# Second layer of the expert choice turned and joined to the first; rounding of expert weights moved; 22 row and result tiles laid in dead buffers

### Which function is being tuned?

```python
# expert choice: 8 experts, k = 2368 // 8 = 296 rows each, hidden width 1024
scores = softmax(xf @ gate_w.T)
vals, idx = top_k(scores.T, k)
y = layernorm(xf[idx])                                     # (k, 8, 256)
h = gelu(einsum('knd,nfd->knf', y, fc1s) + b1s)
out = (einsum('knf,ndf->knd', h, fc2s) + b2s) * kept_w[..., None]
xf = xf.at[idx].add(out)
# retention: per image scores = Q K^T * decay; ret = scores @ V; group norm; gate; Wo
# top-2 of 8 experts by sigmoid scores, hidden width 192, and one shared expert
h = silu(xr @ Wg[e]) * (xr @ Wu[e]);  routed = (h @ Wd[e]) * w
out = shared.at[tok].add(routed)
```

### What was edited?

Three things. In the expert choice the second layer is computed with the output width on partitions and the 296 rows as columns, each hidden slice as soon as it is there, in between the first-layer products (the last two slices in the next step); the result is biased on ScalarE, transposed back and weighted. ScalarE makes all high parts and VectorE all low parts, slice by slice. The bias of the second layer comes with that of the first; the one-hot comparison is one instruction for several tiles.

In the retention stage ScalarE rounds the expert weights in groups 1 to 3 instead of 0 to 2. VectorE makes the low parts of both matrices: experts 0 to 3 in groups 2 and 3, the others in the drain (before, VectorE made one matrix and GpSimd the other).

In the top-2 stage the input tiles lie in `x3` and the result tiles in `h`, 22 of each.

```diff
+    ADDED = {3: (0,), 4: (1,), 5: (2,), 6: (3, 4), 7: (5,)}
+    LATE = {0: 6, 1: 7}
...
+            def added(e, par, j):
+                pe.wait_ge(h_low, NF * e + j + 1)
+                if j == 0:
+                    pe.wait_ge(oT_made, 2 * e)
+                    pe.wait_ge(b_out, 1)
+                for half, bank in enumerate(pO):
+                    cols = slice(half * P, (half + 1) * P)
+                    for n, (a, b) in enumerate(((0, 0), (1, 0), (0, 1))):
+                        mm = nc.tensor.matmul(bank[:, 0:CAP], fc2T[par][a][:, j, cols], hT[b][:, j, :],
+                                              start=(j == n == 0), stop=(j == NF - 1 and n == 2))
+                if j == NF - 1:
+                    mm.then_inc(o_done, 1)
+            def turn_back(e):
+                pe.wait_ge(oT_made, 2 * (e + 1))
+                pe.wait_ge(yt_out, 2 * (e + 1))
+                for j in range(NST):
+                    n = rows_in[j]
+                    for k in range(2):
+                        mm = nc.tensor.transpose(pY[j // 2][0:n, (j % 2) * D + k * P:(j % 2) * D + (k + 1) * P],
+                                                 oT[:, k, j * P:j * P + n], const.ident[:, :])
+                mm.then_inc(turned_back, 1)
             def step(pe, e, half, par):
...
-                for j in range(NST):
-                    waits = {(2, 0): lambda: pe.wait_ge(h_low, NF * (e + 1))} if j == 0 else {}
...
-                    mm = split_product(nc, pO[j // 2][:, (j % 2) * D:(j % 2 + 1) * D],
-                                       [([h[:, f, j * P:(j + 1) * P] for h in hT], [w[:, f, :] for w in fc2T[par]])
-                                        for f in range(NF)], waits, last=(1, 0))
...
+                    if there(e + 1):
+                        weight_transposes(e + 1, half + par, 1 - par, j)
+                    if there(e - 1) and j in LATE:
+                        added(e - 1, 1 - par, LATE[j])
+                    if there(e):
+                        for f in ADDED.get(j, ()):
+                            added(e, par, f)
+                    if there(e - 1) and j == 3:
+                        turn_back(e - 1)
+                    if there(e + 1) and j == 5:
+                        pe.wait_ge(ow_made, NST * e)
+                        row_transposes(e + 1, half + par, 1 - par)
                 if there(e + 2):
+                    pe.wait_ge(h_out, NF * (e + 1))
                     find_tokens(e + 2)
...
+                nc.vector.tensor_tensor(hot[:, t0:t1, :], every(iota_s[:, :], t1 - t0), spread(row_slots, P),
+                                        ALU.is_equal)
...
-    NIN = 8
-    NOW = 4
+    NIN = NT
+    NOW = NT
...
-    prepared = {0: range(0, 3), 1: range(3, 6), 2: range(6, NE)}
+    rounded = {1: range(0, 3), 2: range(3, 6), 3: range(6, NE)}
+    rest_kept = {2: range(0, 3), 3: range(3, 4)}
...
-                for e in prepared.get(g, ()):
+                for e in rounded.get(g, ()):
                     experts.make_high(act, e)
...
             act.wait_ge(tables_made, 1)
+            act.wait_ge(h4_kept, 32 * NG)
...
-                for e in prepared.get(g - 1, ()):
-                    low, whole, high = experts.low_of(pool, e, experts.d)
-                    nc.gpsimd.tensor_tensor(low, whole, high, ALU.subtract).then_inc(experts.d_low, 1)
...
+                if g == NG + 1:
+                    weight_rests(range(4, NE))
...
-                for e in prepared.get(g - 1, ()):
-                    low, whole, high = experts.low_of(dve, e, experts.gu)
-                    nc.vector.tensor_tensor(low, whole, high, ALU.subtract).then_inc(experts.gu_low, 1)
+                if g == NG:
+                    choose_first(t)
+                weight_rests(rest_kept.get(g, ()))
```

More of the change, by code:

```diff
@@ L947, in expert_choice @@
     hi = sb("hi", [R, NE * NT])
-    lo = sb("lo", [R, NE, NT])
+    lo = sb("lo", [R, NE, NT], BF16)
     iota_s = sb("iota_s", [R, P], BF16)
@@ L966, in expert_choice @@
     w_whole = [sb(f"w_whole{i}", [P, 4 * P]) for i in range(2)]
-    b1_rows = sb("b1_rows", [NE, F])
-    b1T = sb("b1T", [P, NF, NE])
-    b2 = [sb(f"b2_{i}", [P, D]) for i in range(2)]
+    b_rows = sb("b_rows", [NE, F + D])
+    bT = sb("bT", [P, NF + 2, NE])
     yg = [sb(f"yg{i}", [P, NST, YW]) for i in range(2)]
@@ L972, in expert_choice @@
     h_whole = [sb(f"h_whole{i}", [P, CAP]) for i in range(2)]
-    hT = two("hT", [P, NF, NST * P])
-    ob = sb("ob", [P, NST, D])
+    hT = two("hT", [P, NF, CAP])
+    oT = sb("oT", [P, 2, CAP])
+    kept = [sb(f"kept{i}", [P, NST]) for i in range(2)]
     ow = sb("ow", [P, NST, D])
@@ L993, in expert_choice @@
     w_here = [sem(f"w_here{i}") for i in range(2)]
-    b2_here = [sem(f"b2_here{i}") for i in range(2)]
-    b1_here, b1_done, b1_out = sem("b1_here"), sem("b1_done"), sem("b1_out")
+    b_here, b_done, b_out = sem("b_here"), sem("b_done"), sem("b_out")
     wt_done, wt_high, wt_out = sem("wt_done"), sem("wt_high"), sem("wt_out")
@@ L999, in expert_choice @@
     yt_done, yt_high, yt_out = sem("yt_done"), sem("yt_high"), sem("yt_out")
-    h_done, h_out, h_low = sem("h_done"), sem("h_out"), sem("h_low")
-    h_high = [sem(f"h_high{i}") for i in range(2)]
-    o_done, ob_made, ow_made = sem("o_done"), sem("ob_made"), sem("ow_made")
+    h_done, h_out, h_high, h_low = sem("h_done"), sem("h_out"), sem("h_high"), sem("h_low")
+    o_done, oT_made, turned_back, kept_made, ow_made = (
+        sem(n) for n in ("o_done", "oT_made", "turned_back", "kept_made", "ow_made"))
+    ADDED = {3: (0,), 4: (1,), 5: (2,), 6: (3, 4), 7: (5,)}
+    LATE = {0: 6, 1: 7}
     scattered = sem("scattered")
@@ L1011, in steps @@
                 step(eng, 2 * i + par, i, par)
-        for e in range(NE - 2, NE):
+        for e in range(NE - 2, NE + 1):
             step(eng, e, e // 2, e % 2)
     def there(e):
-        return not isinstance(e, int) or e < NE
+        return not isinstance(e, int) or 0 <= e < NE
     def weight_bank(par, n):
@@ L1036, in weights @@
                 sp.dma_start(fc2_rows[par][:, :, :], fc2_d[e]).then_inc(w_here[par], 16)
-            def bias2(e, par):
-                sp.dma_start(b2[par][:, :], b2s[bass.ds(e, 1), :].broadcast_to([P, D])).then_inc(b2_here[par], 16)
-            sp.dma_start(b1_rows[:, :], b1s).then_inc(b1_here, 16)
+            sp.dma_start(b_rows[:, 0:F], b1s).then_inc(b_here, 16)
+            sp.dma_start(b_rows[:, F:F + D], b2s).then_inc(b_here, 16)
             weights(0, 0)
-            bias2(0, 0)
             sp.wait_ge(w_here[0], 32)
             weights(1, 1)
-            bias2(1, 1)
             ready.load(sp)
@@ L1051, in _ @@
                     weights(2 * i + u + 2, u)
-                    sp.wait_ge(ob_made, 2 * (2 * i + u + 1))
-                    bias2(2 * i + u + 2, u)
         @block.gpsimd
@@ L1095, in gather @@
                     ).then_inc(y_here[par], 16)
-            for v in hT:
-                last = nc.gpsimd.memset(v[:, :, CAP:NST * P].bitcast(F32), 0.0)
-            last.then_inc(made, 1)
             ready.make_powers(pool, 0)
@@ L1123, in step @@
                     pool.wait_ge(yt_done, 2 * e)
-                    wait_alone(pool, const, ow_made, NST * e)
+                    wait_alone(pool, const, kept_made, e)
                     gather(e + 1, 1 - par)
@@ L1130, in step @@
                     route.make(pool)
-                if not isinstance(e, int) or e > 0:
+                if there(e - 1):
                     scatter(e - 1, 1 - par)
             steps(pool, step)
-            scatter(NE - 1, (NE - 1) % 2)
             pool.wait_ge(scattered, 16 * NST * NE)
@@ L1168, in _ @@
             pe.wait_ge(made, 4)
-            pe.wait_ge(b1_here, 16)
-            for j in range(NF):
-                mm = nc.tensor.transpose(pO[0][:, j * NE:(j + 1) * NE], b1_rows[:, j * P:(j + 1) * P],
+            pe.wait_ge(b_here, 32)
+            for j in range(NF + 2):
+                mm = nc.tensor.transpose(pO[0][:, j * NE:(j + 1) * NE], b_rows[:, j * P:(j + 1) * P],
                                          const.ident[0:NE, 0:NE])
-            mm.then_inc(b1_done, 1)
+            mm.then_inc(b_done, 1)
             for i in range(ROUNDS):
@@ L1212, in _ @@
             row_transposes(0, 0, 0)
-            pe.wait_ge(made, 5)
-            def step(pe, e, half, par):
-                def next_weights(n):
-                    if there(e + 1):
[L1218 to L1236, removed]
-                for j in range(NST):
-                    waits = {(2, 0): lambda: pe.wait_ge(h_low, NF * (e + 1))} if j == 0 else {}
-                    if j < 2:
-                        waits[1, 0] = lambda: next_weights((5, 7)[j])
-                    mm = split_product(nc, pO[j // 2][:, (j % 2) * D:(j % 2 + 1) * D],
-                                       [([h[:, f, j * P:(j + 1) * P] for h in hT], [w[:, f, :] for w in fc2T[par]])
-                                        for f in range(NF)], waits, last=(1, 0))
```

(140 more changed lines are left out.)

### What does the profiler show before the change?

One profiled execution on the slowest core, in us unless ns is written; L12 is line 12 of the kernel. 1 busy time (PEld: TensorE's weight loads), 2 busy tenths in 40 slices (PEclk: granted clock), 3 DMA queues, 4 the chain that ended last, 5 costly groups with the idle time before them and its releaser, 6 DMA issues. The chain is left out here.

```text
span 1067.8 us, 18985 instructions
## 1 busy us (share of the span) xinstructions
PE 818.2 (77%) x5754; PEld 724.4 (68%) x5754; DVE 680.5 (64%) x2022; ACT 361.8 (34%) x871; POOL 453.1 (42%) x443
## 2 busy tenths in 40 slices
PE   2789999999999964136999999248799964679980
PEld 2778898788888854025999988246577742568980
DVE  3378887888877853686877874026889865224440
ACT  3333333333333310033434542145344410334540
POOL 1012233432324322847533441214678867145642
PEclk7789999999999976556999999577899986689995
DMA  5200644466610000620334531670022212246654
GB/s 180 70 26 2 185 135 125 121 184 176 166 36 19 10 17 19 234 80 25 107 108 115 160 73 14 116 167 1 9 51 51 54 43 68 64 79 101 111 82 116
DMA packets 82214, 93.42 MB, mean 87 GB/s; under 512 B 12851, under 2 KB 76573, under 8 KB 82073
## 3 DMA queue, kind: packets, MB, share of 16 engines
q1 hardware_dynamic: 64089, 76.67, 25.1%
q0 software_dynamic: 18048, 15.81, 9.5%
HBM read 48.52 MB, written 46.27 MB: 89 GB/s over the span
## 5 line engine op out<-in xcount | busy, mean ns | idle before, releaser
L2222 POOL DMA_INDIRECT sum_rows<-r_ow,r_xg x44 | 67.9, 1543 | 77.8 <-ACT r_ow L2135 38.3
L661 POOL TENSOR_SCALAR ve<-mv 111x2 f32<-111x2 f32 x33 | 7.2, 219 | 157.6 <-DVE mv L710 156.4
L2156 POOL DMA_INDIRECT sent_rows<-r_x,r_slot x44 | 61.0, 1386 | 19.0 <-issue 19.0
L1092 POOL DMA_INDIRECT yg<-y_rows,to_gather x24 | 24.9, 1036 | 88.1 <-issue 87.2
L674 POOL TENSOR_TENSOR shared<-shared,sinv 111x444 f32<-111x444 f32 x33 | 30.8, 950 | 69.7 <-DVE sinv L757 69.7
L1277 ACT ACTIVATE h_whole<-c_h,b1T 128x296 f32<-128x296 f32 x64 | 32.3, 504 | 72.3 <-PE c_h L2478 72.0
L404 PE MATMUL a_o<-PT,Vbd 74*128 74x296 f32 x132 | 50.1, 463 | 8.3 <-DVE OT_low L767 7.1
L765 DVE CAST OT_high<-a_o 128x296 fp32r<-128x296 f32 x66 | 30.5, 462 | 35.0 <-PE a_o L404 35.0
L578 ACT ACTIVATE PT<-a_pt 74x296 f32<-74x296 f32 x66 | 27.1, 411 | 72.5 <-PE a_pt L397 72.5
L2442 DVE TENSOR_TENSOR r_xT_low<-r_bank,r_xT_high 128x256 fp32r<-128x256 f32 x44 | 18.7, 425 | 51.1 <-ACT r_xT_high L2116 51.0
L1116 POOL DMA_INDIRECT acc_rows<-ow,to_scatter x24 | 38.2, 1590 | 28.4 <-DVE ow L1474 21.7
(11 more groups left out here) (378 smaller groups left out, 2696.1 us busy)
## 6 DMA issues: line engine op xcount, KB each, us to landing
sent_rows<-blank SPq DMA_DIRECT2D x12, 1855.0 KB, 12.1
fc_rows<-in_L_ffn_fc1s_dram SPq DMA_DIRECT2D x8, 1024.0 KB
fc_rows<-in_L_ffn_fc2s_dram SPq DMA_DIRECT2D x8, 1024.0 KB
x_in<-in_x_dram SPq DMA_DIRECT2D x10, 648.0 KB
r_xg<-sent_rows SPq DMA_DIRECT2D x44, 132.5 KB, 2.3
out_dram<-sum_rows SPq DMA_DIRECT2D x1, 2368.0 KB, 10.1
y_rows<-shared SPq DMA_DIRECT2D x11, 198.0 KB, 2.1
acc_rows<-shared SPq DMA_DIRECT2D x11, 192.0 KB, 2.1
```

What stands on the lines that cost most here:

```text
L2156: nc.gpsimd.indirect_dma_start(out=sent_rows[:, :], out_offset=bass.IndirectOffsetOnAxis(ap=slot[0:rows, k, j:j + 1], axis=0), in_=x3[0:ro ...
L2222: nc.gpsimd.indirect_dma_start(out=sum_rows[:, :], out_offset=bass.IndirectOffsetOnAxis(ap=xg[n % NIN][:, D:D + 1].bitcast(I32), axis=0), ...
```

### How long did it take before?

| | |
|---|---|
| median of three runs | 1068.3 us (1068.02 to 1071.12) |
| the profiled execution, its span | 1069.57 us, 1067.8 us |
| TensorE, VectorE, ScalarE, GpSimd busy | 818.2, 680.5, 361.8, 453.1 us |

### What did the forecast say?

TensorE was taken to pace the expert choice, ScalarE's wait for weights the retention stage, buffers and serial scatters the last. Terms 12 + 1 + 12 + 2 + 12 = 39 us off 1068.3 gave 1029 us, range 1012 to 1048.

### Faster or slower?

The kernel now needs 2.9% less time.

The kernel takes 1037.8 us (median of 4 runs, 1036.65 to 1042.18) against 1069.34 us before (4 runs): 31.5 us less, a ratio of 0.971 with a 95% interval of 0.968 to 0.975.

What follows compares the result with a forecast made beforehand.

Steps and rivals of the forecast that it cites:

- 39 were forecast: Whole kernel: 12 + 1 + 12 + 2 + 12 = 39 us off 1068.3.
- two terms: Expert choice, 12 us less over eight experts; top-2 stage, 12 us less from 22 buffers.
- instead of 14: Retention stage: 12 us from rounding one group later, plus about 2 us from moving the low parts.
- 11.6 less, where 12 were forecast: Retention stage: ScalarE's wait for expert weights falls behind running work one group later, 12 us less.
- about 2 us either way: Retention stage: low parts move mostly to the drain, where VectorE has room; counted as 2 us less.
- the eight input buffers: Top-2 stage: they tie a load to a landed scatter; 22 untie it, 12 us less if 30 tiles speed up.
- the serial scatters bound this: Top-2 stage: the serial scatters stay and bound it; no size given.
- the gap gone: Expert choice: the 0.97 us gap ahead of the second-layer products should go, as products start three slots behind their rows.
- six transposes back: Expert choice: they cost about 0.8 us per expert, estimated at 0.135 us each.
- 0.6 us for handoffs: Expert choice: new handoffs, with every rounding on ScalarE, take perhaps 0.6 us of the 2.3 us gained per expert.
- The slow way that was forecast: Expert choice: eight slots chain through ScalarE and VectorE, 56 us more, less 27 gained elsewhere, 1097 us; slower chance 0.05.
- 1 us was forecast: Entry of the expert choice: the fused one-hot comparison takes another 1 us off.

### Why the prediction came near, and which steps of it were off

The kernel became 31.5 us faster; 39 were forecast, and the time lies within the range. That it came so near is in part luck: two terms were too large and one was too small. In the traces the expert choice gave 7.2 us instead of 12 and the scatters of the top-2 stage 1.3 instead of 12, while the first retention groups gave 20.7 instead of 14.

**Main cause.** The retention part of the change: alone it took the kernel from 1070.9 to 1052.1 us, and in the traces the first retention groups went from 117.9 to 97.2 us, 20.7 of the 32.7 us between the profiled spans. It is two costs. ScalarE no longer stands idle for 9.4 us, until the expert weights land, while other groups could run; TensorE, which had waited 11.9 us for it, waits 2.2 us at most in these groups. With the rounding alone set one group later the kernel took 1059.5 us, 11.6 less, where 12 were forecast. The rest is the low parts.

**The low parts were sized wrong.** The prediction priced the move of the low parts, from both engines to VectorE and mostly to the drain, at "about 2 us either way". Undone within the new kernel, it cost about 9 us (1048.8 us against 1071.1, a ratio of 0.980 where the new kernel has 0.971). VectorE's time for them in a group delays that group, because the variance that GpSimd waits for stands behind them in VectorE's order. Three gate-and-up parts took 5.7 us while GpSimd subtracted beside VectorE; three of both matrices take 4.5 us on VectorE alone, and those of four experts now run in the drain, 6 us that end (at 878 us) before the first gathered rows are transposed, at 886.7 us. With all of them made by VectorE in the groups, and none in the drain, the ratio was 0.976; by the traces the drain loses some 1.5 us of what the groups gain. One gate-and-up part took 1.83 to 2.02 us in the kernel before, always beside a subtraction of GpSimd, and 0.93 to 0.95 in the kernel after. With the rounding alone set one group later, VectorE was done with the last two parts before GpSimd began, and these two took 0.9 us each, in the same run in which the others took 1.9. The Trainium skill, "SBUF — State Buffer", section "SBUF: two separate sides", says that a VectorE operation with two SBUF inputs and a GpSimd operation that reads SBUF exclude each other from a shared port pair, whole instruction by whole instruction. The traces agree in the main: three subtractions of each engine side by side took 6.0 us from first start to last end in the kernel before, where one after another they would take about 6.6, an estimate from 0.93 and 1.26 us for one alone.

**The top-2 stage was read by the wrong engine.** The prediction saw TensorE at 2.9 us a tile in one stretch and 2.5 in another, put the difference down to the eight input buffers, and counted 12 us for having 22 instead. It did say that the serial scatters bound this, but gave the bound no price. TensorE did go faster, 2.2 us a tile, and was done 33 us before the last scatter began. But the scatters, each of which waits for an earlier one, took 124.0 us from first to last instead of 125.3. With eight input and four result buffers put back the kernel took 0.972 of the time before instead of 0.971. A step of 4.7 us from one scatter to the next that waits for it stood in the trace of before (4.6 after); the step that failed was to price a pace on TensorE where the chain of waits ran through the scatters.

**The expert choice: mechanism right, one cost missed.** 48 products of 296 columns at 0.135 us instead of 72 at 0.12 us, the gap gone, six transposes back in 0.58 us (0.8 was the estimate): a step in unrolled code fell by 2.3 us, as forecast for one expert ahead of 0.6 us for handoffs. But the stage gained 7.2 us where 12 were forecast, because the four steps that run in a loop did not fall at all. There a new wait for the last GELU stands right in front of 22 small products whose operands have addresses from a register. The prediction's 0.6 us for handoffs did not cover it. These products took 2.7 to 2.9 us instead of 1.0, and behind three of the four such places the granted clock was 0.50 for some 3 us. With that wait moved ahead of two second-layer slices the same products took 1.1 to 1.4 us, the clock stayed at 1.00 where it had fallen, and the kernel took 1025.3 us, 12 us less. The slow way that was forecast, all slots as one chain through ScalarE and VectorE, did not come about: it would have added some 7 us to an expert.

Products with addresses from a register have to be made ready ahead, and are not while the queue stands at a wait. The traces show it: in a looped step TensorE's queue runs a register instruction for each of the 22 products, 2.6 to 2.8 us from first to last in every such step. In the kernel before, and with the wait moved ahead, they began 1.8 to 1.9 us before the first product. In the kernel after they began 0.1 to 0.2 us before it, 0.2 to 0.3 us after the last GELU had ended, so the products went at their pace. Two older waits stand in front of these products in every kernel; they are met early and hold nothing up. In unrolled steps, with constant addresses and the same wait, there are none, and the products took 0.71 us. The weight load was not the reason: the fourth such place, with no load running, took 2.74 us. The Trainium skill, "Advanced Engine Details and Errata", section "Engine Queue Depths", gives TensorE a queue depth of 64; no run here shows how deep it is.

**Entry.** 1 us was forecast and 2.4 came, 2.0 of them in code that was not changed.

### What carries over to other kernels?

Price a stage by the wait that ends last in it: a faster pace on an engine that is not on the chain ends in idle time, here 33 us of it. When work is split between VectorE and GpSimd, compare the duration of one instruction with and without the other engine at work, and look at what stands behind the work in its engine's order; here the drain had room for most of it. In a loop, do not put a wait that is met late right in front of many small products with addresses from a register: put work between, so that their register instructions run ahead under it.

### What was not expected of the hardware?

- A 128 by 768 subtraction on VectorE took 1.83 to 2.02 us beside subtractions of GpSimd and 0.92 to 0.95 us without them.
- 22 products of six columns took 2.7 to 2.9 us behind a wait in looped steps, 1.0 to 1.4 us with work between, and 0.71 us in unrolled steps. A looped step has 22 register instructions for them, 2.6 to 2.8 us from first to last; busy time does not count these.
- At the end of such a slow stretch, or about 1 us behind it, the granted clock fell to 0.50 in three places, all with the weight load running at 360 to 430 GB/s; in the fourth, without a load, the same slow products (2.74 us) left it at 1.00. Without the slow stretch it stayed at 1.00 under the same load. Which of the two, or both together, makes it fall was not tried.
